# Chunks 8 to 19 turned on TensorE, V's prefix banks single, and the constant loads reordered

### What does this kernel compute?

```python
h = layernorm(x)
r, k, v = sigmoid(h @ Wr.T), h @ Wk.T, h @ Wv.T
scale = exp(t * log(sigmoid(decay)))          # per feature
state = cumsum(k * v / clip(scale, 1e-10)) * scale
x = x + rmsnorm(r * state, ln_w) @ Wo.T
W2 = W + up_aux @ (lora_up @ (lora_down @ down_aux))
x = x + layernorm(x) @ W2.T + b
```

### What does the change do?

Chunks 8 to 19 are turned on TensorE between the K and V projections of passes 3 to 12 and evacuated by ScalarE; only chunks 20 to 31 keep the DMA transpose. For that, V uses banks 4 and 5 alone from pass 2 on, and banks 6 and 7 take the turned chunks; the own half's K and V move to banks 6 and 7. The table of constants is the first load, its exponential comes behind chunk 2's normalisation, and the decay's logarithm behind chunk 5's. The loads of Wr and Wo start at chunks 14 and 15 instead of 8, and the low-rank constants are loaded ahead of them instead of behind.

```diff
         def turn_bank(c):
-            return PS[:, (1, 5, 3, 7)[c % 4] * 512: ...
+            k = (1, 5, 3, 7)[c % 4] if c < 8 else 6 + c % 2
+            return PS[:, k * 512:(k + 1) * 512].bitcast(BF16)
+        def turns_of(n):
+            return {3: (8, 9), 4: (10,), 5: (11,), 6: (12,), 7: (13, 14), 8: (15,),
+                    9: (16,), 10: (17,), 11: (18,), 12: (19,)}.get(n, ())
...
+            e.dma_start(out=cst[:], in_=cst_h).then_inc(d_cst, 16)
             x_load(0)
             e.dma_start(out=ident[:], in_=id_h).then_inc(d_id, 16)
             x_load(2)
-            e.dma_start(out=cst[:], in_=cst_h).then_inc(d_cst, 16)
...
-            for c in range(8, 24):
+            for c in range(20, 24):
                 transpose_chunk(c)
...
             def block_ready(q):
-                for r in range(4):
-                    e.wait_ge(d_T[r], d_T_count(4 * q + r))
+                if q < 5:
+                    e.wait_ge(a_ev, 4 * q + 4)
+                else: ...
             def turn(c):
                 e.wait_ge(a_ap, c + 1)
...
+                elif c >= 8:
+                    e.wait_ge(v_uv, 2)
+                    e.wait_ge(a_ev, c - 1)
...
             def v_bank(n):
-                return 4 + 2 * (n % 2)
+                return 6 if n == 1 else 4
...
                 if n == 8:
+                    for c in turns_of(n):
+                        turn(c)
+                    e.wait_ge(v_uv, n)
+                    proj(bank(v_bank(n)), WV, m, 2 * blk)
                     block_ready(3)
                 proj(bank(k_bank(n) + 1), WK, m, 2 * blk + 1).then_inc(p_k, 1)
...
-                e.wait_ge(v_uv, n - 1)
-                proj(bank(v_bank(n)), WV, m, 2 * blk)
+                if n != 8:
+                    for c in turns_of(n):
+                        turn(c)
+                    e.wait_ge(v_uv, 1 if n == 2 else n)
+                    proj(bank(v_bank(n)), WV, m, 2 * blk)
                 proj(bank(v_bank(n) + 1), WV, m, 2 * blk + 1).then_inc(p_v, 1)
...
# VectorE
-            for c in range(4):
+            for c in range(5):
                 stats(c)
             e.wait_ge(a_pro, 1)
...
-            stats(4)
-            stats(5)
+            for c in range(5, 8):
+                stats(c)
             e.wait_ge(a_pro, 2)
...
-            for c in range(6, 8):
-                stats(c)
...
# ScalarE
-            e.wait_ge(d_cst, 16)
-            e.activation(out=e8[:], in_=cst[:, 0:8], func=AF.Exp, ...
             normalise(0)
             for c in range(1, 8):
                 normalise(c)
                 evacuate(c - 1)
-                if c == 4:
+                if c == 2:
+                    e.wait_ge(d_cst, 16)
+                    e.activation(out=e8[:], in_=cst[:, 0:8], func=AF.Exp, ...
+                if c == 5:
                     e.wait_ge(v_pro, 3)
                     e.activation(out=lnd[:], in_=dec[:], func=AF.Ln ...
...
             for n in range(NP):
+                if n == 8:
+                    evacuate(15)
                 normalise(8 + n)
                 x_load(11 + n)
                 if n + 2 < NP:
                     decay_prefix(n + 2)
+                if n != 8:
+                    for c in turns_of(n):
+                        evacuate(c)
...
# GpSimd
+            e.dma_start(out=ldT[:], in_=ldT_h).then_inc(d_lora, 16)
+            ...                                  # luT, da, uaT likewise
             e.wait_ge(a_ap, 8)
             for c in range(8, 24):
                 rsqrt_first(c)
-                kc = (c - 8) // 2
-                if c % 2 == 0:
-                    wo_load(kc)
-                else:
-                    weights(WR, Wr_h, kc, d_wr)
+                if 14 <= c < 22:
+                    weights(WR, Wr_h, c - 14, d_wr)
+                if 15 <= c < 23:
+                    wo_load(c - 15)
+                if c >= 16:
+                    kc = c - 16
                     e.wait_ge(d_wo[kc % 2], 16 * (kc // 2 + 1))
...
             wf_load(0)
             wf_load(1)
-            e.dma_start(out=ldT[:], in_=ldT_h).then_inc(d_lora, 16)
-            ...                                  # luT, da, uaT likewise
```

More of the change, by code:

```diff
@@ L180, in turn_bank @@
         def turn_bank(c):
-            return PS[:, (1, 5, 3, 7)[c % 4] * 512:
-                      ((1, 5, 3, 7)[c % 4] + 1) * 512].bitcast(BF16)
+            k = (1, 5, 3, 7)[c % 4] if c < 8 else 6 + c % 2
[3 more added lines that the diff above has]
+                    9: (16,), 10: (17,), 11: (18,), 12: (19,)}.get(n, ())
         def d_T_count(c):
-            return 16 * (c // 4 - 1)
+            return 16 * (c // 4 - 4)
         def e_own(i):
@@ L196, in o_bank @@
         def o_bank(g):
-            return 4 if g in (13, 15) else 2
+            return 6 if g in (13, 15) else 2
         def f_bank(g):
-            return 0 if g == 14 else 6
+            return 0 if g == 14 else 4
         wf_stage = (X1[0], X1[1])
@@ L209, in transpose_chunk @@
                 e.wait_ge(a_ap, c + 1)
-                if c >= 12:
+                if c >= 24:
                     e.wait_ge(d_T[c % 4], d_T_count(c - 4))
-                if c >= 16:
-                    e.wait_ge(p_v, 8 if c < 24 else 16)
+                e.wait_ge(p_v, 8 if c < 24 else 16)
                 e.dma_start_transpose(lnT_chunk(c), lnc_of(c)[:]
@@ L283, in block_ready @@
             def block_ready(q):
-                for r in range(4):
-                    e.wait_ge(d_T[r], d_T_count(4 * q + r))
+                if q < 5:
+                    e.wait_ge(a_ev, 4 * q + 4)
+                else:
+                    for r in range(4):
+                        e.wait_ge(d_T[r], d_T_count(4 * q + r))
             def turn(c):
@@ L290, in turn @@
                     e.wait_ge(d_id, 16)
-                if c >= 4:
+                if 4 <= c < 8:
                     e.wait_ge(a_ev, c - 3)
+                elif c >= 8:
+                    e.wait_ge(v_uv, 2)
+                    e.wait_ge(a_ev, c - 1)
                 for k in range(8):
@@ L363, in tensor_program @@
                     e.wait_ge(d_wv[m], 16)
-                e.wait_ge(v_uv, n - 1)
-                proj(bank(v_bank(n)), WV, m, 2 * blk)
+                if n != 8:
[3 more added lines that the diff above has]
+                    proj(bank(v_bank(n)), WV, m, 2 * blk)
                 proj(bank(v_bank(n) + 1), WV, m, 2 * blk + 1).then_inc(p_v, 1)
             def low_rank(k):
-                pair = 2 if k % 2 == 0 else 6
+                pair = 2 if k % 2 == 0 else 4
                 if k == 0:
@@ L451, in tensor_program @@
                 e.wait_ge(v_uk, 16 + i)
-                if i == 0:
-                    e.wait_ge(v_uv, 15)
-                proj(bank(4), WK, m, 4 + b).then_inc(p_k, 1)
+                proj(bank(6), WK, m, 4 + b).then_inc(p_k, 1)
                 if i >= 1:
                     e.wait_ge(v_uv, 16 + i)
-                proj(bank(5), WV, m, 4 + b).then_inc(p_v, 1)
+                proj(bank(7), WV, m, 4 + b).then_inc(p_v, 1)
                 if b == 0:
@@ L543, in vector_program @@
                 e.wait_ge(v_uk, n + 1)
-                e.scalar_tensor_tensor(KP[:], KP[:], 1.0, bank(4 + 2 * (n % 2), 2),
+                e.scalar_tensor_tensor(KP[:], KP[:], 1.0, bank(6 if n == 1 else 4, 2),
                                        ALU.mult, ALU.mult,
@@ L629, in vector_program @@
                 e.wait_ge(a_e, 16 + i + 1)
-                e.scalar_tensor_tensor(kp_own(i), e_own(i), 1.0, bank(4),
+                e.scalar_tensor_tensor(kp_own(i), e_own(i), 1.0, bank(6),
                                        ALU.min, ALU.mult).then_inc(v_uk, 1)
@@ L636, in vector_program @@
                 e.wait_ge(v_uk, 16 + i + 1)
-                e.tensor_tensor(kp_own(i), kp_own(i), bank(5), ALU.mult
+                e.tensor_tensor(kp_own(i), kp_own(i), bank(7), ALU.mult
                                 ).then_inc(v_uv, 1)
@@ L690, in staging_free @@
                 p = c - 4 if c < 26 else c - 2
-                if p < 8:
+                if p < 20:
                     e.wait_ge(p_t, p + 1)
@@ L704, in evacuate @@
                 e.wait_ge(p_t, c + 1)
+                if c >= 16:
+                    e.wait_ge(p_v, 8)
                 e.activation(out=lnT_chunk(c),
@@ L748, in scalar_program @@
                          )
-            e.wait_ge(d_cst, 16)
-            e.activation(out=e8[:], in_=cst[:, 0:8], func=AF.Exp, scale=-1.0
-                         ).then_inc(a_pro, 1)
             normalise(0)
@@ L755, in scalar_program @@
                 evacuate(c - 1)
-                if c == 4:
+                if c == 2:
+                    e.wait_ge(d_cst, 16)
+                    e.activation(out=e8[:], in_=cst[:, 0:8], func=AF.Exp, scale=-1.0
+                                 ).then_inc(a_pro, 1)
+                if c == 5:
                     e.wait_ge(v_pro, 3)
@@ L854, in wo_load @@
                             ).then_inc(d_wo[kc % 2], 16)
```

(8 more changed lines are left out.)

### What does the profiler show before the change?

The page is one execution under the profiler, slowest core; times in us unless marked ns, Lnnn a source line. Parts: engine busy times, 40 slices in busy tenths (PEclk is TensorE's granted clock), DMA queues, the critical chain, the costliest instruction groups (busy, mean ns, idle before and its releaser), DMA issues.

```text
span 495.9 us, 6542 instructions; the slowest of 8 cores (486.0 to 495.9 us)
## 1 busy us (share of the span) xinstructions
PE 418.6 (84%) x2036; PEld 193.3 (39%) x2036; DVE 305.1 (62%) x524; ACT 131.0 (26%) x142; POOL 104.3 (21%) x170
## 2 busy tenths in 40 slices
PE   0178999419999659877999999999999999998954
PEld 0155444104444223232444444444444444443421
DVE  2443855306555727666888778676767767766762
ACT  1456434302443401232333222132122222102210
POOL 3344427121444601011022102010100100101210
PEclk9999999859999959898999999999999999999997
DMA  8989999984666840436463244123123123213423
GB/s 212 242 145 192 145 169 209 145 117 106 171 154 146 224 157 23 127 106 172 97 146 76 64 127 94 61 82 106 44 63 107 43 65 106 78 52 106 149 79 135
DMA packets 58050, 60.03 MB, mean 121 GB/s; under 512 B 44426, under 2 KB 44426, under 8 KB 58016
## 3 DMA queue, kind: packets, MB, share of 16 engines
q1 hardware_dynamic: 48144, 30.99, 26.8%
q0 software_dynamic: 6272, 15.52, 16.9%
q10 hardware_dynamic: 3600, 13.11, 8.6%
HBM read 47.32 MB, written 8.39 MB: 112 GB/s over the span
## 4 chain that ended last, share of the span: by engine, by line
PE 71%; DMA 10%; DVE 6%; issue 4%; ACT 4%; POOL 3%; SPq 1%; ACTq 0%; DVEq 0%; POOLq 0%
PE PS L310 49%; PE PS L420 9%; PE PS L439 9%; DMA lnT<-lnc 3%; DMA cst_t<-cst 3%; ACT lnc L699 2%; PE PS L302 1%; DMA yT<-uaT 1%; DMA ln2T<-lnc 1%; PE PS L403 1%; DVE X L600 1%; ACT lnT L705 1%; ACT lnc L739 1%; DVE WF L563 1%; PE PS L294 1%
## 5 line engine op out<-in xcount | busy, mean ns | idle before, releaser
L310 PE MATMUL PS<-lnT,WK 128*128 128x512 bf16 x496 | 118.8, 388 | 17.4 <-DMA lnT<-lnc 17.4
L310 PE MATMUL PS<-lnT,WV 128*128 128x512 bf16 x496 | 115.8, 381 | 0.0
L310 PEld LDWEIGHTS PS<-lnT,WK 128*128 128x128 bf16 x496 | 48.5, 99 | 80.2 <-issue 25.9
L310 PEld LDWEIGHTS PS<-lnT,WV 128*128 128x128 bf16 x496 | 48.8, 99 | 59.6 <-issue 2.3
L310 PE MATMUL PS<-lnT,WR 128*128 128x512 bf16 x256 | 63.0, 390 | 9.3 <-ACT TH L731 9.3
L439 PE MATMUL PS<-WF,ln2T 128*128 128x512 bf16 x256 | 59.6, 387 | 9.0 <-DMA ln2T<-lnc 8.8
L699 ACT ACTIVATE lnc<-XT,nb,rs 128x1024 bf16<-128x1024 f32 x27 | 33.3, 1238 | 124.7 <-POOL nb L805 124.7
L420 PE MATMUL PS<-WO,yT 128*128 128x512 bf16 x256 | 57.9, 379 | 0.0
L538 DVE SCALAR_TENSOR_TENSOR KP<-ET,cE,PS 128x1024 f32<-128x1024 f32 x16 | 20.5, 1280 | 55.1 <-PE PS L310 45.9
L739 ACT ACTIVATE lnc<-X,nb,rs 128x1024 bf16<-128x1024 f32 x16 | 19.9, 1241 | 96.3 <-POOL nb L820 96.3
L644 DVE TENSOR_TENSOR_SCAN STA<-dec,carry,KP 128x512 f32<-128x512 f32 x32 | 41.1, 1284 | 5.9 <-DVE KP L637 5.9
(11 more groups left out here) (80 smaller groups left out, 343.7 us busy)
## 6 DMA issues: line engine op xcount, KB each, us to landing
XT<-x_own ACTq DMA_DIRECT2D x16, 512.0 KB, 4.7
XR<-x_own SPq DMA_DIRECT2D x16, 512.0 KB, 3.6
out<-X SPq DMA_DIRECT2D x16, 512.0 KB, 2.9
X<-WfT POOLq DMA_DIRECT2D x8, 512.0 KB, 4.7
XT<-x_pre ACTq DMA_DIRECT2D x6, 512.0 KB, 9.1
XT<-x_pre SPq DMA_DIRECT2D x5, 512.0 KB, 8.7
WK<-WkT POOLq DMA_DIRECT2D x8, 256.0 KB, 9.6
WV<-WvT POOLq DMA_DIRECT2D x8, 256.0 KB, 11.0
```

The costliest lines, as they stand in the source:

```text
L310: ins = e.matmul(psum, W[:, m * 1024 + kc * 128: m * 1024 + (kc + 1) * 128], lnT[:, o:o + 512], start=(kc == 0), stop=(kc == 7))
```

### How fast was the old version?

| measure | before |
|---|---|
| time, median of 3 runs | 496.61 us (495.8 to 497.78) |
| profiled execution, its own time | 497.65 us |
| its span on the slowest core | 495.9 us |
| TensorE busy | 418.6 us (84%) |
| VectorE busy | 305.1 us (62%) |
| ScalarE busy | 131.0 us (26%) |
| VectorE pass over K's two banks (L538), mean | 1280 ns |
| granted clock of this core, mean | 0.958 |

### What did the forecast say?

TensorE was taken to bound most of the prefix, interrupted by three waits. The start (-6.5 us), chunks 8 to 15 (-10) and the low-rank constants (about -8) summed to -24.5 us: 472 us, range 465 to 481 us.

### Did it help?

Faster: a run takes 3.0% less time than it did.

| measure | before | after |
|---|---|---|
| time, median of 4 runs | 496.21 us (495.76 to 497.78) | 481.62 us (480.53 to 483.19) |
| ratio, 95% interval | | 0.9703 [0.9666, 0.9740] |
| span of the profiled execution, slowest core | 495.9 us | 480.3 us |
| TensorE busy on that core | 418.6 us (84%) | 423.7 us (88%) |
| ScalarE busy on that core | 131.0 us | 142.2 us |

A forecast was written before the change was run, and what follows sets the result against it.

The forecast's parts named there:

- the low-rank constants: Before the low-rank product: the 8.9 us wait goes, 24 matmuls gain 2.5 us, 3 us may return; about -8 us.
- the turns: Prefix, chunks 8 to 15: the 17.4 us DMA transpose wait goes, against 6.5 us of turns and 1 us of wait; -10 us.
- the start: Before the full passes: with both orders changed, chunk 2's arrival and chunks 4 and 5 set the pace; about -6.5 us.
- the walk: At the start: the chain of normalise, turn and evacuate followed to its end near 37 us instead of 43.
- Wf's loads and the waits on tanh: After the low-rank constants' wait: these stay and may take 3 us of the gain back.
- V's single banks: Prefix: they cost nothing, as V's VectorE pass (1.28 us) ends inside the next K projection (3.46 us).

### Why was the prediction right in its direction and too large in its size?

**The main cause of the measured outcome** is that two waits of TensorE went together, for the turned chunks and for the low-rank constants; since the time is that of the slowest of eight cores, neither removal is worth much without the other. Against 496 to 497 us before, the kernel with the low-rank loads early and nothing else took 493.57 us (ratio 0.991). The complete change with only those loads put back late took 497.16 us (ratio 0.998). Both together took 481.62 us (ratio 0.970). The parts add up to 1.1% on their ratios and measure 3.0%.

With the early constants alone no core waited for them, and in the profiled execution the six cores whose chunks were turned in time ended at 475.3 to 480.9 us; the two whose DMA transposes landed late (waits of 13.8 and 14.5 us) ended at 484.7 and 488.8 us and were the time. With the turns alone no core was late at the prefix (the own half's first Wr projection began at 158.7 to 160.5 us on the eight), but each of the eight then stood 10.7 to 12.4 us before the low-rank product. Before the change the late core had ended only 2.7 us behind the next one (495.9 against 493.2 us), and with the turns alone the cores came to the low-rank product 2.2 us later in the mean than the seven others had before (173.2 against 171.0 us), so of those 2.7 us nothing showed in the time. On one core the two waits do add up: core 6 stood 17.4 us and then 8.9 us, where the others stood 7.0 to 8.0 and 9.4 to 11.8 us, and with both gone its two stretches became 9.1 and 11.75 us shorter. GpSimd issues the constants behind factors that come from the core's own last passes over the prefix, so on a late core they come late too (the last one issued at 172.0 us on core 6, at 162.6 us on core 0). The later loads of Wr and Wo, which came with the change, were not tested by themselves; whether they alone would have kept the old transposes from being late is open.

**Wrong: the start, forecast at -6.5 us, measured at nothing.** The step that failed was: "I walk the chain of normalise, turn and evacuate to its end near 37 us instead of 43". On the slowest core that chain's last projections began at 43.49 us against 43.22, and the full passes at 45.45 us against 45.13; on the mean of eight cores the last half projection ended at 45.3 us both times. The new start put into the kernel before gave 496.56 us, and taken out of the kernel after it gave 482.84 us: nothing, from either side. The start makes up 6.8 of the about 9 us by which core 6 fell short of the forecast.

Two things were left out of the walk. First, putting the 12 KB of constants first delayed the large loads behind them by far more than its own issue of about 0.45 us: on core 6 chunk 0's statistics began at 9.65 us instead of 7.25, and chunk 2's at 18.44 instead of 14.55 (in the mean of eight cores 10.3 instead of 7.7, and 18.7 instead of 14.6). With the constants loaded behind chunk 2 again, these began at 7.9 and 15.3 us in the mean, and on the mean of eight cores the first projections began 3.4 us earlier and the full passes 2.5 us earlier; the change thus undid about that much of its own gain. The Trainium skill, "DMA: Bandwidth & Descriptors", section "Queues, rings and completion order", says that each DMA engine serves its queues in rotation, a packet at a time. No run here shows the order inside the engines, and why the delay grows on the way stays open.

Second, turning chunks is not a chain of ScalarE alone. TensorE's queue holds the first halves of pass 0's projections (3.57 us) ahead of chunk 2's turn, and a whole projection of pass 1 ahead of each of the turns of chunks 5 and 6. From the first of them to the full passes it takes 20.2 us before (24.96 to 45.13 us) and 21.5 us after (23.94 to 45.45 us), with waits for ScalarE among it and, after the change, matmuls at the lower clock (0.65 granted from 31.6 to 35 us, 1.00 before). Even a first projection at 20.8 us, in the mean with the constants loaded behind chunk 2, led only to 42.8 us and not to 37.

**Right on the slowest core, and misread for the kernel: the turns.** The forecast was -10 us (17.4 us of wait against 6.5 us of turns and 1 us of new waits), and core 6 measured -9.1. That it came so close is partly luck: the turns took 0.45 us instead of the 0.54 I had used and slow matmuls behind the long wait went as well (8 in 3.4 us instead of 1.7), which I had not counted, but the new waits were 4.3 us instead of 1. The wait itself was that of an outlier, though. On the other seven cores it was 7.0 to 8.0 us, about what the turns and their waits cost (12 x 0.45 + 4.3 = 9.7 us). On core 0 the own half's first Wr projection began at 158.6 us before and 159.4 us after. So the turns insure against a late core and gain nothing on a usual one, while the sum had them as a gain that stands alone.

**Right: the low-rank constants.** Forecast -11.4 us with 3 us given back later, measured -11.75 us with 2.6 us given back on the slowest core. The size of what was given back was right, its reason was not: I had put it down to Wf's loads and the waits on tanh, but no part is longer waiting (8.9 us on tanh after, 9.3 before). It goes with a lower clock, 0.86 granted from 180 to 190 us and 0.88 from 190 to 232 us after, and 0.93 from 200 to 250 us before: the eight Wr matmuls behind each of the three waits took 2.72, 1.89 and 3.57 us before, and 3.28, 3.29 and 2.88 us after, with the groups behind the last of them slow as well.

**Not forecast: 2.3 us in the last half of the kernel.** There the change only renumbers PSUM banks. Behind the wait for a second-norm transpose 16 matmuls of Wf took 5.30 us after and 3.61 before, and the last 16 took 5.8 us instead of 5.4. The granted clock was 0.88 from 420 us to the end after, and 0.94 from 430 us to the end before. The Trainium skill, "TensorE: Matmul & The Clock Gate", section "HAM oscillation — how this bites in real kernels", says that TensorE's idling in a wait lets its clock fall and that this is paid anew each time; the traces agree: in the long wait on core 6 before, 0.50 (1.2 GHz) was granted from 99.5 to 109.2 us, and the 8 matmuls behind it took 3.4 us, where 8 took 1.73 us later. Which of the short waits is followed by slow matmuls differed between the two traces and was only argued, not tested.

**V's single banks cost nothing, as said:** no wait of TensorE on VectorE stands among those of the profiled core in the prefix. The banks were not changed by themselves.

### What carries over to other kernels?

Before a wait on the slowest core goes into a sum, look at the same wait on the other cores: ten microseconds of it may be an outlier that moves from core to core, and what its removal is worth is then set by the next core. The time is a maximum over the cores. A cure for the late core alone leaves the wait that all of them have, and a cure for the wait of all leaves the late core; either alone can measure as next to nothing, so test both together before dropping one. A chain that passes between two engines is walked on both queues, with every instruction that stands between its links.

### What did the runs show that was not expected?

- DMA transposes of one 128 x 1024 bf16 chunk landed after 6.3 to 7.1 us (median of a core, between 60 and 112 us) on seven cores of one execution and after 16.0 us on the eighth, whose loads of Wr were late too (13.7 us instead of 4.2). Over ten runs of the kernel with the early constants, the slowest core was one of five. Why the transfers of one core back up was not tested.
- Moving a 12 KB load ahead of the 512 KB loads made two of these land 2.4 and 3.9 us later on core 6, with an issue only 0.46 us later.
- The constants' own 12 KB took 16.40 us to land when issued behind them.
